# Random-feature attention: norms by logarithm and exponential, and a new order of the work on four engines

## The chip, the cores and the metric

The kernel runs on one core of a Trainium2 chip. The metric is the device time of one execution in microseconds. TensorE (PE, its weight loads PEld), VectorE (DVE), ScalarE (ACT) and GpSimd (POOL) each work through a queue of their own in order; SyncE (SP) issues all DMAs of the stages told of here. They wait for each other by semaphores.

## What is computed

The input is x of shape (32, 256, 128). A first layer is attention by random features, with a layer norm ahead, one behind, and a residual; a second is a sandwich of two blocks of window attention and a gated feed-forward, with the same norms and residual. The change lies in the first, whose core is, for 16 heads of 8 dimensions and 64 features:

```python
def _feature_map(x, rf):
    proj = jnp.einsum('bhnd,fd->bhnf', x, rf) / jnp.sqrt(jnp.float32(NUM_FEATURES))
    norm = jnp.linalg.norm(x, axis=-1, keepdims=True)
    return jnp.exp(proj - norm)
...
q_prime = _feature_map(q, random_features)
k_prime = _feature_map(k, random_features)
kv = jnp.einsum('bhnf,bhnd->bhfd', k_prime, v)
normalizer = jnp.einsum('bhnf,bhf->bhn', q_prime, k_prime.sum(axis=2))
out = jnp.einsum('bhnf,bhfd->bhnd', q_prime, kv) / (normalizer[..., None] + 1e-06)
```

All arithmetic on TensorE is in float32.

## The kernel before, in words

The order on every engine is written out by hand: a function per engine (`a_sync`, `a_pool`, `a_act`, `a_pe`, `a_dve`) issues the work of one step, and `steps` calls it for step i = -4 to 32, the middle in a loop of two steps. A step works on several of the 32 sequences at once, each in another state: sequence i+4 is loaded (`on.load`), i+3 gets its statistics (`on.pre`), i+2 is normalized and transposed (`on.next`), i+1 is projected to q and k (`on.ahead`), i gets its norms, v and key features (`on.now`), i-1 its query features, the product of keys and values and the weighted values (`on.behind`), i-2 is divided by the normalizer and projected out (`on.tail`), i-3 is normalized, added to x and normalized again for the next layer (`on.last`). In the last call of the stage, and for the two last sequences, parts of these functions are issued between the first slots of the window attention.

The way of one sequence through the part that changes: TensorE projects q and k into bank 4 (L595, `qk_ps`). ScalarE squares it into `a_sq` (L533) and copies it to `qkT` (L535, `sq`). TensorE sums the squares of each head with a matrix of ones, into bank 4 again (L570, `ss_ps`). ScalarE takes the root into `nrm` (L511, Sqrt) and GpSimd makes two masked copies of `qkT`, `qkm` (L487). VectorE joins norm and copy in two halves into `xn2` (L664), so that one product gives projection minus norm (L604 for keys into `kf_ps`, L552 for queries into `qf_ps`, both into banks 0 to 3), and ScalarE takes Exp of it: `kf` (L523), `qf` (L506). The values are projected (L588) and copied to `vaug` (L515). TensorE multiplies keys and values (L563), VectorE copies the result (`a_kvT`, L643), TensorE transposes it (L580), VectorE puts it in place (`kvb`, L655), and TensorE weighs the values and the normalizer at once (L617, `o_ps`). ScalarE adds epsilon (`a_rd`, L530), VectorE takes the reciprocal (L636) and multiplies (`a_oT`, L639), TensorE projects out (L574), VectorE adds the bias (`a_y`, L671). Three pairs of GpSimd instructions per step make 1/sqrt(variance + eps) (`inv_std`, L393 and L395) for the three layer norms; L476 adds the residual (`a_x1`), L494 makes the normalized output (`a_yo`). The normalizations on VectorE are at L417, statistics at L409 and L413.

Sqrt and Exp belong to different table sets of ScalarE, so every step has two loads, at L511 and, by a small Exp into `a_exp` placed there for it, at L519. Weights of later stages are issued by SP between steps (`late_loads`, behind the y store), and VectorE makes the masks and the scaled rotary tables in the last steps (`setup_late`, L248 and L253).

Of the kernel before, what the change touches and what calls it, by code (L numbers as in the profile page):

```python
# [22 lines left out]
P = 128  # L23
# [7 lines left out]
MASKED = -2.0 ** 100  # L31

# [49 lines left out]
def build(nc, x, w_qkv, w_out, b_out, rf, wqkv, q_scale, k_scale, wo, ln_g, ln_b, w1, b1, w2, b2, out,  # L82
# [17 lines left out]
    with ExitStack() as ctx:  # L100
# [15 lines left out]
        eps_a = sb("eps_a", [P, 1])  # L116
        tabs = sb("tabs", [P, 4, TPB, DH])
# [94 lines left out]
        def setup_gpsimd(pool):  # L212
# [5 lines left out]
            nc.gpsimd.memset(eps_a[:], EPS_A).then_inc(set_c, 1)  # L218

# [48 lines left out]
        def setup_done(eng):  # L268
            eng.wait_ge(set_done, N_SET)
            eng.wait_ge(set_c, 4)  # L270
            eng.wait_ge(w_in, n_w[0])
# [8 lines left out]
        def sa(name, shape, dt=F32):  # L280
# [187 lines left out]
        def a_pool(pool, i, on, odd=True, part=None):  # L468
# [8 lines left out]
            if on.tail and part in (None, 1):  # L477
                inv_std(pool, a_ve2[:], a_rs2[:], a_mv2[:, :, 1], A["mv2"], k + 1, A["ve2"], A["rs2"])
            if on.last and part in (None, 2):
                inv_std(pool, a_ve3[:], a_rs3[:], a_mv3[:, :, 1], A["mv3"], n + 1, A["ve3"], A["rs3"])  # L480
            if on.pre:
                inv_std(pool, a_ve[:], a_rs[:], a_mv[:, :, 1], A["mv"], i + 4, A["ve"], A["rs"])
            if on.ahead:
# [5 lines left out]
                j.then_inc(A["qkm"], 1)  # L489
            if on.last and part in (None, 3):  # L490
# [7 lines left out]
        def a_act(act, i, on, odd=True):  # L498
            p = par_of(i, odd)
            n = i - 1  # L500

            if on.behind:
                act.wait_ge(A["qf_ps"], n + 1)
                until(act, A["o_ps"], n)
                for g in range(2):
                    nc.scalar.activation(qf[:, 4 * g:4 * g + 4].rearrange("p j n -> p (j n)"), psA[g], ACT.Exp  # L506
                                         ).then_inc(A["qf"], 1)
            if on.now:
                act.wait_ge(A["ss_ps"], i + 1)
                until(act, A["xn2"], 2 * i)  # L510
                nc.scalar.activation(nrm[:], bank[4][:], ACT.Sqrt).then_inc(A["nrm"], 1)  # L511
# [5 lines left out]
                e.then_inc(A["v"], 1)  # L517
            if on.now:
                nc.scalar.activation(a_exp[:], half_neg[:, 0:1], ACT.Exp)  # L519
# [6 lines left out]

# [4 lines left out]
            if on.ahead:  # L531
                act.wait_ge(A["qk_ps"], i + 2)
                nc.scalar.activation(a_sq[:], bank[4][:], ACT.Square)  # L533
                until(act, A["qkm"], i + 1)
                nc.scalar.copy(qkT[:], bank[4][:]).then_inc(A["sq"], 1)  # L535
# [5 lines left out]
        def a_pe(pe, i, on, odd=True):  # L541
# [3 lines left out]

            if on.behind:

# [20 lines left out]
            if on.now:  # L568
                pe.wait_ge(A["sq"], i + 1)
                nc.tensor.matmul(bank[4][:], hones[:, 0:P], a_sq[:], start=True, stop=True).then_inc(A["ss_ps"], 1)  # L570
# [20 lines left out]
            if on.ahead:  # L591
                pe.wait_ge(A["xT"], i + 2)
                until(pe, A["nrm"], i + 1)
                for c in range(2):
                    m = nc.tensor.matmul(bank[4][:, c * N:(c + 1) * N], wT[:, c, :], a_xT[:, 1 - p], start=True, stop=True)  # L595
                m.then_inc(A["qk_ps"], 1)
# [31 lines left out]
        def a_dve(dve, i, on, odd=True, part=None):  # L628
# [3 lines left out]
            l = i - 3  # L632
            if on.tail and part in (None, 0):
# [5 lines left out]
                nc.vector.tensor_tensor(a_oT[:], bank[7][:, 0:N], a_rr[:], ALU.mult).then_inc(A["o"], 1)  # L639
            if on.behind:  # L640
# [3 lines left out]
            if on.pre:  # L644
                dve.wait_ge(A[f"x_in{1 - p}"], 16 * half_count(i + 3))
                until(dve, A["rs"], i + 3)
                moments(xa[:, 1 - p], a_st, A["st"])
# [11 lines left out]
            if on.now:  # L659
                dve.wait_ge(A["nrm"], i + 1)  # L660
# [49 lines left out]
        def half_count(n):  # L710

            return n // 2 + 1
# [900 lines left out]
```

## Time and profile before

| | us |
|---|---|
| median of 3 runs | 1714.16 (1713.69 to 1716.4) |
| the profiled execution | 1715.42 |
| its span, first to last instruction | 1713.6 |
| busy in the span: TensorE / VectorE / ScalarE / GpSimd | 1602.7 / 1452.1 / 1312.7 / 1173.4 |

The busy shares of the whole span, 94, 85, 77 and 68%, are means over a stage of random features, which ends near 346 us, and two blocks of window attention and feed-forward behind it. A row of the timeline merges like instructions that follow each other (x2, x32) and gives the idle time of the engine ahead of them with what ended it. In each step of the stage TensorE issues several groups of small products side by side, so its busy time is the union of their durations.

### The profile page before, as it was taken

Reading aid. Unit: us, or ns where it says so; the run is one execution under the profiler, and the core shown is the slowest. Engines: PE = TensorE matmul, PEld = TensorE weight load, DVE = VectorE, ACT = ScalarE, POOL = GpSimd, SP = SyncE. Lnnn points to the kernel's source line nnn. Section 1 sums busy time; section 2 is a strip of 40 time slices with the busy share of each in tenths; the row PEclk is TensorE's granted clock in tenths of the full one; section 3 lists DMA queues with packets and bytes.
Section 4 is the critical chain, followed back from the end, with each engine's and each line's share of the span. In section 5 each row is a group of like instructions: output and inputs, shape, how many; then the busy total and the mean of one; then the engine's idle time right before and its main releaser. Section 6 shows DMA issues by size and latency. Waiting matters only on the chain. (4 is left out here: it accounts for less than half of the span.)

```text
span 1713.6 us, 54722 instructions
## 1 busy us (share of the span) xinstructions
PE 1602.7 (94%) x18117; PEld 1100.4 (64%) x18117; DVE 1452.1 (85%) x3252; ACT 1312.7 (77%) x3620; POOL 1173.4 (68%) x1144
## 2 busy tenths in 40 slices
PE   5899989879999999999989998999999999998997
PEld 3566656546767776777766665766777676775664
DVE  4778888789999999999967768999999999996996
ACT  5889999848999999999972226999999999995221
POOL 2677777768777777777753326777777777775664
PEclk9999999989999999999999999999999999999999
DMA  3211111111111111111123321111111111113442
GB/s 112 65 46 56 55 49 52 48 47 42 44 40 40 43 34 43 46 34 43 41 63 93 94 71 33 45 42 38 43 35 41 46 34 43 44 34 87 120 122 84
DMA packets 201098, 93.80 MB, mean 55 GB/s; under 512 B 82578, under 2 KB 192060, under 8 KB 201020
## 3 DMA queue, kind: packets, MB, share of 16 engines
q1 hardware_dynamic: 201020, 92.80, 20.7%
q8 instruction: 44, 0.72, 0.2%
q14 instruction: 34, 0.28, 0.1%
HBM read 50.74 MB, written 25.23 MB: 44 GB/s over the span
## 5 line engine op out<-in xcount | busy, mean ns | idle before, releaser
L905 ACT ACTIVATE pr<-banks,nb,rr 128x128 f32<-128x128 f32 x1024 | 454.1, 457 | 22.7 <-DVE nb L974 19.1
L806 POOL TENSOR_TENSOR rr<-ss,half_neg 128x16 f32<-128x16 f32 x128 | 374.6, 2927 | 19.0 <-POOL ss L803 17.0
L823 POOL TENSOR_TENSOR pr<-pr,rl 128x512 f32<-128x512 f32 x256 | 266.9, 1043 | 100.9 <-DVE rl L936 100.9
L1281 ACT ACTIVATE f_g<-banks,b_s 128x512 f32<-128x512 f32 (+1 forms) x96 | 65.8, 685 | 202.7 <-PE banks L1365 193.5
L944 DVE TENSOR_REDUCE ss<-sq 128x16 f32<-128x1024 f32 x128 | 156.1, 1219 | 70.3 <-ACT sq L854 58.3
L905 ACT ACTIVATION_READ_ACCUMULATOR pr<-banks,nb,rr 128x1 f32 x1024 | 209.4, 205 | 0.0
L952 DVE TENSOR_REDUCE mx<-banks 128x8 f32<-128x1024 f32 x128 | 155.5, 1215 | 7.9 <-PE banks L1087 7.9
L814 POOL TENSOR_TENSOR krot<-ka,rr 128x512 f32<-128x512 f32 x128 | 134.5, 1051 | 22.0 <-POOL rr L806 11.7
L1033 PE MATMUL banks<-ident,pr 128*128 128x128 f32 x1024 | 140.7, 280 | 5.9 <-POOL pr L823 5.9
L1155 PE MATMUL banks<-pT,vt 128*64 128x64 f32 x3072 | 137.0, 224 | 0.0
L1138 PE MATMUL banks<-wo_s,oT 128*128 128x128 f32 x1024 | 136.3, 276 | 0.1
L1104 PE MATMUL banks<-wqkv_s,hT 128*128 128x512 f32 x256 | 132.6, 600 | 3.5 <-ACT hT L861 3.5
L1087 PE MATMUL banks<-kT,qT 64*64 64x128 f32 x2048 | 134.2, 271 | 0.0
L1045 PE MATMUL banks<-wqkv_s,hT 128*128 128x512 f32 x256 | 133.0, 602 | 0.8 <-ACT sq L889 0.8
L1127 PE MATMUL banks<-wqkv_s,hT 128*128 128x512 f32 x256 | 131.3, 595 | 0.0
L1033 PEld LDWEIGHTS banks<-ident,pr 128*128 128x128 f32 x1024 | 109.9, 141 | 28.3 <-issue 21.7
L1138 PEld LDWEIGHTS banks<-wo_s,oT 128*128 128x128 f32 x1024 | 125.3, 193 | 0.4 <-ACT oT L875 0.3
L960 DVE TENSOR_TENSOR ka<-m1k,m2k 128x512 f32<-128x512 f32 x128 | 123.0, 961 | 0.1
L1155 PEld LDWEIGHTS banks<-pT,vt 128*64 128x64 f32 x3072 | 117.0, 138 | 7.8 <-issue 0.3
L1087 PEld LDWEIGHTS banks<-kT,qT 64*64 64x64 f32 x2048 | 120.2, 134 | 0.0
L896 ACT COPY pT<-banks 128x512 f32<-128x512 f32 x128 | 75.0, 586 | 56.5 <-PE banks L1033 56.5
L803 POOL TENSOR_SCALAR ss<-ss 128x16 f32<-128x16 f32 x128 | 32.7, 256 | 119.4 <-DVE ss L944 119.2
(126 smaller groups left out, 4192.2 us busy)
## 6 DMA issues: line engine op xcount, KB each, us to landing
ve<-vt SPq DMA_DIRECT2D x128, 128.0 KB, 2.2
hs<-y_d SPq DMA_DIRECT2D x128, 64.0 KB, 1.9
yt<-y_d SPq DMA_DIRECT2D x64, 128.0 KB, 2.1
y_d<-yn SPq DMA_DIRECT2D x64, 128.0 KB, 2.0
f_h<-y_d SPq DMA_DIRECT2D x128, 64.0 KB, 2.0
f_y<-y_d SPq DMA_DIRECT2D x64, 128.0 KB, 2.2
xa<-in_L_attn_x SPq DMA_DIRECT2D x32, 128.0 KB, 2.1
xr<-in_L_attn_x SPq DMA_DIRECT2D x32, 128.0 KB, 2.4
```

The source lines that it names most:

```text
L806: nc.gpsimd.tensor_tensor(rr[:, r, :], ss[:, r, :], half_neg[:], ALU.pow).then_inc(T["rr"], 1)
L814: nc.gpsimd.tensor_tensor(krot[:, X.t, :].rearrange("p (h d) -> p h d", d=DH), ka[:, X.t, :].rearrange("p (h d) -> p h d", d=DH), rr[:, 2 ...
L823: nc.gpsimd.tensor_tensor(pr[:, e], pr[:, e], rl[:, e].unsqueeze(2).broadcast_to([P, UH, P]), ALU.mult).then_inc(T[("ne", "no")[e]], 1)
L905: a = nc.scalar.activation(pr[:, e, j, :], bank[e][:, j * P:(j + 1) * P], ACT.Exp, bias=nb[:, X.t, UH * e + j:UH * e + j + 1], scale=rr[:, ...
L944: nc.vector.tensor_reduce(ss[:, 2 * X.p + X.t, :], sq[:].rearrange("p (h d) -> p h d", d=DH), AX.X, ALU.add).then_inc(T["ss"], 1)
L952: nc.vector.tensor_reduce(mx[:], psA[0].rearrange("p (j k) -> p j k", k=P), AX.X, ALU.max).then_inc(T["mx"], 1)
L1033: m = nc.tensor.transpose(b[:, j * P:(j + 1) * P], src[:, j * P:(j + 1) * P], ident[:])
L1045: nc.tensor.matmul(v_bank(X)[:], hT[:, X.t, :], wqkv_s[:, l, 2 * INNER:], start=True, stop=True).then_inc(T["v_ps"], 1)
L1087: m = nc.tensor.matmul(o, q, own, start=False, stop=True, skip_group_check=True)
L1104: nc.tensor.matmul(q_bank(X)[:], hT[:, X.t, :], wqkv_s[:, l, 0:INNER], start=True, stop=True).then_inc(T["q_ps"], 1)
L1138: m = nc.tensor.matmul(bank[5][:, 0:D], oT[:, X.t, c, :], wo_s[:, l, c, :], start=(c == 0), stop=(c == 3))
L1155: m = nc.tensor.matmul(bank[4][64 * e:64 * e + 64, j * P + 64 * w:j * P + 64 * w + 64], vt[:, X.p, X.t, h, :] if w else early, pT[:, e, j, ...
```

## The change

ScalarE's root becomes two passes, Ln(s + 2^-60) and Exp(0.5 * that), with a semaphore `ln` between them. One table set that holds Ln and Exp is loaded by hand ahead of the stage, Gelu's ahead of each feed-forward, and the first again ahead of the second block; automatic loads and the small Exp go. On each engine the instructions of a step are put in a new order; their shapes stay. TensorE: the sums of squares first, then query features and key-value products, then the next sequence's projection (which waits for `ln`, not `nrm`). ScalarE: norm, qf, Square, vaug, qkT, kf, a_rd, a_xT. VectorE: reciprocal, a_oT, first half of xn2, a_kvT, second half, a_y, kvb, x statistics, and the rest as before. GpSimd: `qkm` directly behind a_x1 and ahead of the three inverse deviations. The order in SP's queue is unchanged.

The diff, cut to its core:

```diff
@@ constants, setup_gpsimd @@
+TINY = 2.0 ** -60
+LN_EXP, GELU = "natural_log_exp_and_others", "gelu_and_others"
...
+            nc.gpsimd.memset(tiny[:], TINY).then_inc(set_c, 1)
@@ a_pool @@
-            if on.tail and part in (None, 1):
-                inv_std(pool, a_ve2[:], a_rs2[:], a_mv2[:, :, 1], A["mv2"], k + 1, A["ve2"], A["rs2"])
-            if on.last and part in (None, 2):
-                inv_std(pool, a_ve3[:], a_rs3[:], a_mv3[:, :, 1], A["mv3"], n + 1, A["ve3"], A["rs3"])
-            if on.pre:
-                inv_std(pool, a_ve[:], a_rs[:], a_mv[:, :, 1], A["mv"], i + 4, A["ve"], A["rs"])
             if on.ahead:
                 pool.wait_ge(A["sq"], i + 2)
                 until(pool, A["xn2"], 2 * i + 2)
...
                 j.then_inc(A["qkm"], 1)
+            if on.tail and part in (None, 1):
+                inv_std(pool, a_ve2[:], a_rs2[:], a_mv2[:, :, 1], A["mv2"], k + 1, A["ve2"], A["rs2"])
+            if on.last and part in (None, 2):
+                inv_std(pool, a_ve3[:], a_rs3[:], a_mv3[:, :, 1], A["mv3"], n + 1, A["ve3"], A["rs3"])
+            if on.pre:
+                inv_std(pool, a_ve[:], a_rs[:], a_mv[:, :, 1], A["mv"], i + 4, A["ve"], A["rs"])
@@ a_act @@
+            if on.now:
+                act.wait_ge(A["ss_ps"], i + 1)
+                until(act, A["xn2"], 2 * i)
+                nc.scalar.activation(nrm[:], bank[4][:], ACT.Ln, bias=tiny[:, 0:1]).then_inc(A["ln"], 1)
+                act.wait_ge(A["ln"], i + 1)
+                nc.scalar.activation(nrm[:], nrm[:], ACT.Exp, scale=0.5).then_inc(A["nrm"], 1)
             if on.behind:
                 act.wait_ge(A["qf_ps"], n + 1)
...
+            if on.ahead:
+                act.wait_ge(A["qk_ps"], i + 2)
+                nc.scalar.activation(a_sq[:], bank[4][:], ACT.Square)
             if on.now:
-                act.wait_ge(A["ss_ps"], i + 1)
-                until(act, A["xn2"], 2 * i)
-                nc.scalar.activation(nrm[:], bank[4][:], ACT.Sqrt).then_inc(A["nrm"], 1)
                 act.wait_ge(A["v_ps"], i + 1)
...
+            if on.ahead:
+                until(act, A["qkm"], i + 1)
+                nc.scalar.copy(qkT[:], bank[4][:]).then_inc(A["sq"], 1)
             if on.now:
-                nc.scalar.activation(a_exp[:], half_neg[:, 0:1], ACT.Exp)
                 act.wait_ge(A["kf_ps"], i + 1)
...
-            if on.ahead:
-                act.wait_ge(A["qk_ps"], i + 2)
-                nc.scalar.activation(a_sq[:], bank[4][:], ACT.Square)
-                until(act, A["qkm"], i + 1)
-                nc.scalar.copy(qkT[:], bank[4][:]).then_inc(A["sq"], 1)
@@ a_pe @@
+            if on.now:
+                pe.wait_ge(A["sq"], i + 1)
+                nc.tensor.matmul(bank[4][:], hones[:, 0:P], a_sq[:], start=True, stop=True).then_inc(A["ss_ps"], 1)
             if on.behind:
                 pe.wait_ge(A["kf"], 2 * n + 2)
...
                 m.then_inc(A["kvT_ps"], 1)
-            if on.now:
-                pe.wait_ge(A["sq"], i + 1)
-                nc.tensor.matmul(bank[4][:], hones[:, 0:P], a_sq[:], start=True, stop=True).then_inc(A["ss_ps"], 1)
+            if on.ahead:
+                pe.wait_ge(A["xT"], i + 2)
+                until(pe, A["ln"], i + 1)
+                for c in range(2):
+                    m = nc.tensor.matmul(bank[4][:, c * N:(c + 1) * N], wT[:, c, :], a_xT[:, 1 - p], start=True, stop=True)
+                m.then_inc(A["qk_ps"], 1)
             if on.tail:
                 pe.wait_ge(A["o"], k + 1)
...
                 m.then_inc(A["v_ps"], 1)
-            if on.ahead:
-                pe.wait_ge(A["xT"], i + 2)
-                until(pe, A["nrm"], i + 1)
...
-                m.then_inc(A["qk_ps"], 1)
@@ a_dve @@
+            def bias_half(a):
+                nc.vector.scalar_tensor_tensor(out=xn2[:, p, a].rearrange("p q n -> p (q n)"), in0=nrm[:],
+                                               scalar=hones[:, P + 5 - a:P + 6 - a], in1=qkm[:, a],
+                                               op0=ALU.mult, op1=ALU.add).then_inc(A["xn2"], 1)
...
                 nc.vector.tensor_tensor(a_oT[:], bank[7][:, 0:N], a_rr[:], ALU.mult).then_inc(A["o"], 1)
+            if on.now:
+                dve.wait_ge(A["nrm"], i + 1)
+                dve.wait_ge(A["qkm"], i + 1)
+                until(dve, A["qf_ps"], i - 1)
+                bias_half(0)
             if on.behind:
                 dve.wait_ge(A["kvT_ps"], n + 1)
...
-            if on.pre:
-                dve.wait_ge(A[f"x_in{1 - p}"], 16 * half_count(i + 3))
-                until(dve, A["rs"], i + 3)
-                moments(xa[:, 1 - p], a_st, A["st"])
+            if on.now:
+                bias_half(1)
+            if on.tail and part in (None, 1):
+                dve.wait_ge(A["w_ps"], k + 1)
+                if on.last:
+                    until(dve, A["yn"], l)
+                nc.vector.tensor_tensor(a_y[:, p], bank[7][:, 0:N].rearrange("p (t d) -> p t d", d=D),
+                                        bout[:].unsqueeze(1).broadcast_to([P, TPB, D]), ALU.add).then_inc(A["y"], 1)
             if on.behind:
                 dve.wait_ge(A["kv_ps"], n + 1)
...
                 j.then_inc(A["kv"], 1)
-            if on.now:
-                dve.wait_ge(A["nrm"], i + 1)
...
+            if on.pre:
+                dve.wait_ge(A[f"x_in{1 - p}"], 16 * half_count(i + 3))
+                until(dve, A["rs"], i + 3)
+                moments(xa[:, 1 - p], a_st, A["st"])
@@ block.scalar @@
+            nc.scalar.preload_act_table_set(LN_EXP)
             setup_done(act)
...
             for l in range(L):
+                if l:
+                    nc.scalar.preload_act_table_set(LN_EXP)
                 t_slots(act, slot(l), lambda k: None, lambda k: None)
+                nc.scalar.preload_act_table_set(GELU)
                 f_steps(act, parts(l))
```

## Rows read from the trace of the kernel before

**Rows 1.** Instructions of line 511: count, ns min/median/max, first and last start
```profile
L511 ACT ACTIVATE nrm<-banks x32: 597/597/597, 21.6 to 334.4; 128x512 f32<-128x512 f32 x32
```

**Rows 2.** Busy us (and instructions) of PE, PEld, DVE, ACT, POOL; clock; DMA
```profile
100.00:300.00 200.00, 178.91 (x2626) 120.25 (x2618) 162.23 (x525) 183.49 (x283) 155.39 (x221) 1.00 0.18 53
```

**Rows 3.** Timeline (start, duration, engine, line, [idle <-releaser]): weight loads of L552
```profile
200.53 0.74 PEld L552 LDWEIGHTS banks<-xn,rfx 32*128 32x128 f32 x16 [0.17 <-ACT kf L523]
...
210.53 0.74 PEld L552 LDWEIGHTS banks<-xn,rfx 32*128 32x128 f32 x16 [0.17 <-ACT kf L523]
...
220.42 0.74 PEld L552 LDWEIGHTS banks<-xn,rfx 32*128 32x128 f32 x16 [0.17 <-ACT kf L523]
```

**Rows 4.** Timeline of one step, ScalarE
```profile
200.30 0.47 ACT L530 ACTIVATE a_rd<-banks,eps_a 128x256 f32<-128x256 f32 x1
...
201.88 1.98 ACT L506 ACTIVATE qf<-banks 128x1024 f32<-128x1024 f32 x2
...
203.87 1.28 ACT L511 ACT_TABLE_LOAD   x1
...
205.17 0.60 ACT L511 ACTIVATE nrm<-banks 128x512 f32<-128x512 f32 x1
...
206.11 1.28 ACT L519 ACT_TABLE_LOAD   x1
...
208.44 1.94 ACT L523 ACTIVATE kf<-banks 128x1024 f32<-128x1024 f32 x2 [0.83 <-PE banks L604]
```

**Rows 5.** Timeline of the same step, VectorE and GpSimd
```profile
201.04 1.75 DVE L636 RECIPROCAL a_rr<-a_rd 128x256 f32<-128x256 f32 x1
...
203.26 0.41 DVE L643 COPY a_kvT<-banks 128x256 f32<-128x256 f32 x1
...
203.90 2.04 POOL L487 TENSOR_TENSOR qkm<-qkT,hones 128x512 f32<-128x512 f32 x2
...
204.44 0.73 DVE L655 COPY kvb<-banks 64x64 f32<-64x64 f32 x4
...
206.03 1.56 DVE L664 SCALAR_TENSOR_TENSOR xn<-nrm,hones,qkm 128x512 f32<-128x512 f32 x2 [0.86 <-ACT nrm L511]
...
208.86 0.79 POOL L476 TENSOR_TENSOR a_x<-a_y,xr 128x256 f32<-128x256 f32 x1 [0.77 <-DVE a_y L417]
...
209.69 0.49 DVE L409 BATCH_NORM_STATS2 a_st<-a_x 128x6 f32<-128x128 f32 x2 [0.23 <-POOL a_x L476]
...
210.34 0.51 DVE L413 BATCH_NORM_AGGREGATE a_mv<-a_st 128x2 f32<-128x6 f32 x6 [0.16 <-DVE a_st L409]
```

**Rows 6.** Timeline of the same step, TensorE products and weight loads
```profile
202.62 1.12 PE L570 MATMUL banks<-a_sq,hones 128*128 128x512 f32 x2
...
205.91 1.10 PE L595 MATMUL banks<-a_xT,wT 128*128 128x256 f32 x4 [1.05 <-ACT nrm L511]
...
206.97 1.21 PEld L604 LDWEIGHTS banks<-rfx,xn 32*128 32x128 f32 x32 [0.36 <-DVE xn L664]
...
208.30 1.93 PE L617 MATMUL banks<-qf,kvb 128*32 128x256 f32 x32
```

**Rows 7.** Timeline of VectorE at 83 us; instructions of line 253
```profile
83.72 0.48 DVE L409 BATCH_NORM_STATS2 a_st<-xa 128x6 f32<-128x128 f32 x2 [4.09 <-DMA xa<-in_L_attn_x]
...
L253 DVE TENSOR_TENSOR ltab<-tabs,scales x8: 257/282/287, 320.6 to 330.4; 128x128 f32<-128x128 f32 x8
```

**Rows 8.** Timeline of ScalarE at the start
```profile
14.54 1.28 ACT L539 ACT_TABLE_LOAD   x1 [14.54 <-PE banks L625]
```

**Rows 9.** Line 417's a_xn (min/median/max); timeline of a_xn and yo where neighbours differ
```profile
L417 DVE TENSOR_SCALAR a_xn<-xa,a_mv,a_rs x64: 330/341/762, 13.0 to 318.5; 128x128 f32<-128x128 f32 x64
...
307.89 1.02 DVE L417 TENSOR_SCALAR a_xn<-xa,a_mv,a_rs 128x128 f32<-128x128 f32 x2
...
205.93 2.17 POOL L494 TENSOR_SCALAR a_yo<-a_x,a_mv,a_rs 128x128 f32<-128x128 f32 x2
...
341.90 1.59 POOL L494 TENSOR_SCALAR a_yo<-a_x,a_mv,a_rs 128x128 f32<-128x128 f32 x2 [0.22 <-POOL a_rs L395]
```

More of the change, by code:

```diff
@@ L116, in build @@
         eps_a = sb("eps_a", [P, 1])
+        tiny = sb("tiny", [P, 1])
         tabs = sb("tabs", [P, 4, TPB, DH])
@@ L269, in setup_done @@
             eng.wait_ge(set_done, N_SET)
-            eng.wait_ge(set_c, 4)
+            eng.wait_ge(set_c, 5)
             eng.wait_ge(w_in, n_w[0])
@@ L590, in a_pe @@
                 m.then_inc(A["v_ps"], 1)
-            if on.ahead:
-                pe.wait_ge(A["xT"], i + 2)
-                until(pe, A["nrm"], i + 1)
-                for c in range(2):
-                    m = nc.tensor.matmul(bank[4][:, c * N:(c + 1) * N], wT[:, c, :], a_xT[:, 1 - p], start=True, stop=True)
-                m.then_inc(A["qk_ps"], 1)
             if on.now:
@@ L658, in a_dve @@
                 j.then_inc(A["kv"], 1)
-            if on.now:
-                dve.wait_ge(A["nrm"], i + 1)
-                dve.wait_ge(A["qkm"], i + 1)
-                until(dve, A["qf_ps"], i - 1)
-                for a in range(2):
-                    nc.vector.scalar_tensor_tensor(out=xn2[:, p, a].rearrange("p q n -> p (q n)"), in0=nrm[:],
-                                                   scalar=hones[:, P + 5 - a:P + 6 - a], in1=qkm[:, a],
-                                                   op0=ALU.mult, op1=ALU.add).then_inc(A["xn2"], 1)
-            if on.tail and part in (None, 1):
-                dve.wait_ge(A["w_ps"], k + 1)
-                if on.last:
-                    until(dve, A["yn"], l)
-                nc.vector.tensor_tensor(a_y[:, p], bank[7][:, 0:N].rearrange("p (t d) -> p t d", d=D),
-                                        bout[:].unsqueeze(1).broadcast_to([P, TPB, D]), ALU.add).then_inc(A["y"], 1)
+            if on.pre:
+                dve.wait_ge(A[f"x_in{1 - p}"], 16 * half_count(i + 3))
+                until(dve, A["rs"], i + 3)
+                moments(xa[:, 1 - p], a_st, A["st"])
             if on.last and part in (None, 1):
```

2 rows, old and new, of the table A are left out of this document.

## The prediction

> **What bounds the kernel now.** I first look where the changed stage lies: its 32 norms start between 21.6 and 334.4 us [rows 1]. What follows, some 1370 of the 1713.6 us, is window attention and feed-forward, where the change touches only the place of three table loads; the argument is about the 32 steps. Then the busy time in the stage's steady part: the granted TensorE clock is 1.00, and no engine is full, for of 200 us TensorE is busy 178.9, ScalarE 183.5, VectorE 162.2, GpSimd 155.4 [rows 2].
>
> Next the length of a step, from the query features' products of three steps in a row [rows 3]: 200.53 to 220.42 us is two steps, 9.95 us each, or 20.1 steps in the 200 us. Per step that makes TensorE 8.90 us busy, ScalarE 9.13, VectorE 8.07, GpSimd 7.73. From the first norm to the last are 312.8 us, 31 intervals, of which 31 x 9.95 = 308.5 are plain steps and 4.3 are something else.
>
> Then the timeline of one step, engine by engine. ScalarE [rows 4] is one unbroken run from kf (208.44) through a_rd, Square, copies and qf to the table load for Sqrt and nrm; then it loads the table back and waits 0.83 us for the key features. VectorE's xn2 starts at 206.03 [rows 5]; the profile names nrm, which ended at 205.17 + 0.60 = 205.77, but the masked copy qkm on GpSimd ended last, at 203.90 + 2.04 = 205.94. So two chains end within 0.2 us of each other: ScalarE's order with a table load in it, and GpSimd's order with three inverse deviations ahead of qkm. TensorE's next projection (L595) starts 1.05 us late, behind nrm as well [rows 6]. That is the reading: a change that mends only one of the two would gain 0.2 us a step; this one moves both.
>
> **The change, part by part.**
> *Table loads.* Each step has two of 1.28 us [rows 4]; the next instruction starts about 0.02 us behind one, so a load costs its duration. Both go, with the small Exp that hid the second. Added is one more pass: Ln from PSUM, then Exp in place in SBUF, with a wait between. Neither stands in the trace. The nearest row is Sqrt on the same 128x512 tile, 0.60 us [rows 4]. The lower end for each is that 0.60; the upper end 0.94, twice a_rd, which has a bias operand and half the columns in 0.47. I take 0.65, near the row with the same tile; at 0.94 the norm loop below grows by 0.6. ScalarE's 9.13 becomes about 9.13 - 2.57 - 0.2 + 0.7 = 7.1 us. It has then over 1.4 us to spare, so where the vaug and qkT copies stand in its queue costs nothing; the spare time hides that qkT now stands behind vaug's wait for the value projection. Without it, each us of that wait would delay qkm and the next sums by one.
>
> *Masked copy early on GpSimd.* It adds no work. qkm (two instructions) goes past the three inverse deviations (six instructions); those now start behind it, up to 2.04 us later [rows 5] if the statistics are there first. Who waits for them: next step's a_y2 and x statistics on VectorE, more than 5 us into its step (below), and the store of y, behind whose wait the next x load stands in SP's queue. GpSimd at 7.73 us of work has about 0.9 us to spare in a step of 8.7.
>
> *Sums first, next projection early on TensorE.* The same instructions in another order. What goes is the wait of 1.05 us; the projection now needs Ln only, and two groups (features, key-value) lie between. TensorE's busy 8.90 us contain real waits under running matmuls: 0.36 before the key features and 0.17 before the query features [rows 3, 6]. So its own order takes between 8.37 and 8.90 us a step; I take 8.65, the middle.
>
> *VectorE.* The same instructions; xn2 is split round a_kvT and both go ahead of a_y and kvb, the x statistics behind kvb. The new wait is that a_kvT, and behind it kvb and all of TensorE's output products, now stand in line behind xn2's wait for nrm and qkm. Its 8.07 us plus two waits that stay, 0.23 for x1 and 0.16 for its own statistics [rows 5], are 8.46.
>
> So four engine sums: 7.1, 7.7, 8.46, 8.65. Next the loops through several engines, at 0.15 us a hand-over (kf ends at 208.44 + 1.94 = 210.38, the products that wait for it start at 210.53 [rows 3, 4]), Ln and Exp at 0.65, the short VectorE copies at 0.41, half an xn2 at 0.78 [rows 5]:
> - Output loop: output products 1.93, a_rd 0.47, reciprocal 1.75, a_oT 0.41, xn2 half 0.78, a_kvT 0.41, xn2 half 0.78, a_y 0.41, kvb 0.73, three hand-overs: 8.1 us [rows 4 to 6].
> - Norm loop: sums 1.12, Ln and Exp 1.30, xn2 half to kvb as before 3.11, output products and transposes 210.53 - 208.30 = 2.23, four hand-overs: 8.4 us [rows 3, 5, 6].
> - GpSimd loop: xn2 1.56, the copies to kvb 1.55, x statistics and a_y2 about 1.0, x1 0.79, qkm 2.04, three hand-overs: 7.4 us [rows 5].
>
> None exceeds 8.65, but the norm loop lies only 0.3 below, so a part of these will show. The step ends between 8.5 (VectorE and TensorE at their lower ends) and 8.9 (TensorE as recorded). I take 8.7.
>
> *What is not a plain step.* Most of the old stage's 4.3 us come from x loads. SP issues late weights behind its y store, and the next x load queues behind these: VectorE sat 4.09 us before the x statistics at 83.72 [rows 7]. In the new order these statistics stand behind kvb, at reciprocal 1.75 + 3 x 0.41 + 1.56 + 0.73 = 5.3 us into VectorE's step instead of 1.75 + 2 x 0.41 = 2.6, and GpSimd reaches its y store earlier after the statistics (qkm no longer lies between). So most of the stall should go; I keep 1 us of it (bounds 0 and 4). Against that, the masks and rotary tables (8 instructions of 0.28 us [rows 7] and a cast) fall on a VectorE that had idle time and now has nearly none: +1.5 us (0 to 2.5). At the start, the first table load of 1.28 us stood between the first transposed tile and its copy, with TensorE waiting [rows 8]; now it is loaded while inputs arrive: -1.3 us. The later loads (Gelu, back to Exp, Gelu) are as many as before and stand at the same places of ScalarE's order, where it waits for the next stage's first products: 0 (1.28 each without that cover).
>
> **Sum.** New: 31 x 8.7 + 1 + 1.5 = 272.2 us against 312.8, so -40.6; with the start -41.9. The profiled execution took 1715.4 us (span 1713.6, 1.8 around it), 1.3 above the median of the runs, 1714.2. 1714.2 - 41.9 = 1672.
>
> **Rivals.**
> *Shared-port stretch, smaller gain.* The trace shows VectorE and GpSimd slowing each other: an a_xn lasts 341 ns in the median and up to 762, and two took 1.02 us where they met x1; y's two instructions took 2.17 us beside xn2 and 1.59 beside the reciprocal [rows 9]. With both denser, such meetings are more frequent. If 0.4 to 0.9 us a step come onto VectorE, the step is 9.0 to 9.5: 31 x 0.3 to 31 x 0.8 on top, 1681 to 1697. Against it: some of this is already in the 8.07. By the Trainium skill (GPSIMD Engine Reference, Key points) GpSimd shares its SBUF interfaces with VectorE and contends with VectorE instructions that have two SBUF inputs or run in a two-port mode; the two rows agree in direction (2.17 against 1.59, 762 ns against 341).
> *Slower: GpSimd becomes the bound.* If the long GpSimd instructions (qkm 2.04, x1 0.79, y 1.59, together 4.4 us [rows 5, 9]) met VectorE all the time, they would stretch. From 9.95 - 7.73 = 2.2 us, half their length, a step is longer than before; at 1.7 times, 3.1 us more, it is 10.8, and the stage 31 x 0.85 - 1.3 - 2 = 23 us longer: 1737. Against it: y's stretch as a pair is 1.36 times, and qkm at 2.04 lay beside VectorE's copies without one.
> *The table set doesn't hold both.* If two loads a step remain, ScalarE is at 9.13 + 0.5 = 9.6 us; with the waits between, 9.6 to 9.95. The stage gains 11 to 0 us: 1703 to 1714, likeliest 1708. Against it: the load is issued once, ahead of the loop, and names one set for both.
> *Larger gain.* TensorE packs at its lower end and VectorE's two waits vanish: 8.1 to 8.4, 1653 to 1662.
>
> **How the numbers follow.** Forecast (8.5 to 8.9 a step, 1662 to 1681 with the bounds of the extras): 0.62. Smaller gain, 1681 to 1698: 0.19. Larger gain: 0.08. Loads remain: 0.05 (0.03 of it within 0.2%). GpSimd bound: 0.06. About 0.2%, 3.4 us, is what a measurement of this kernel can tell from no change. Faster 0.91, same 0.03, slower 0.06. The range is 1660 to 1698: the forecast with all its bounds and the smaller gain.
>
> **What would show it.** Norms: 32 starts of Ln some 272 us from first to last; no table load between them; ScalarE about 7 us busy a step with idle time before kf or vaug. The wait of L595 for nrm is gone and TensorE over 95% busy in the steady stretch, or VectorE without a wait over 0.3 us: one of the two must hold, or the step is set by a loop. If xn2 still waits over 0.5 us, for nrm or qkm, the norm or GpSimd loop was costed too low; if a_yo, qkm or a_xn last longer than in the rows here, the shared port decided. From the last norm to the end must stay 1713.6 - 334.4 = 1379 us within 3; if not, the seam has moved. A step over 9.3 us would make the prediction wrong.

## The result, and the profile after

| | us |
|---|---|
| before, median (in the same runs) | 1713.93 |
| after, median of 4 runs | 1666.49 (1664.15 to 1667.17) |
| ratio | 0.9722, 95% interval 0.971 to 0.9734 |
| the profiled execution after, and its span | 1664.15, 1662.4 |

The change makes the kernel 47 us faster; 1672 was forecast, with a range of 1660 to 1698. All of it lies in the stage of the random features.

The page of the changed kernel gives the busy times of the whole span; then the view of all instructions on the tile `nrm` (count, ns min/median/max, first and last start), which answers to [rows 1]; then the view of busy time in a stretch (PE, PEld, DVE, ACT, POOL, granted clock, DMA), which answers to [rows 2].

```profile
PE 1586.0 (95%) x18117; PEld 1094.6 (66%) x18117; DVE 1445.4 (87%) x3252; ACT 1250.6 (75%) x3556; POOL 1168.7 (70%) x1145
...
L508 ACT ACTIVATE nrm<-banks,tiny x32: 687/687/712, 21.1 to 283.3; 128x512 f32<-128x512 f32 x32
L510 ACT ACTIVATE nrm<-nrm x32: 629/630/632, 21.8 to 284.0; 128x512 f32<-128x512 f32 x32
...
100.00:200.00 100.00, 100.00 (x1552) 69.33 (x1554) 91.45 (x311) 84.41 (x144) 90.49 (x132) 1.00 0.22 63
```

First to last norm is 262.2 us instead of 312.8 [rows 1]: 50.6 us less. The first starts 0.5 us earlier; from the last to the end are 1662.4 - 283.3 = 1379.1 us, against 1713.6 - 334.4 = 1379.2 before. TensorE is busy 100.00 of 100 us, where it was 178.91 of 200 [rows 2]. (A busy TensorE in this view is one without an idle row; running products may still hide short waits.)

The timeline of one step, by engine (start, duration, engine, line; in brackets the idle time before it and what ended it):

```profile
188.45 0.44 PE L629 MATMUL banks<-ident,a_xn 128*128 128x128 f32 x2
188.73 1.02 PE L553 MATMUL banks<-a_sq,hones 128*128 128x512 f32 x2
...
191.77 1.13 PE L579 MATMUL banks<-a_xT,wT 128*128 128x256 f32 x4
...
193.94 1.17 PE L608 MATMUL banks<-rfx,xn 32*128 32x128 f32 x32
195.04 1.93 PE L621 MATMUL banks<-qf,kvb 128*32 128x256 f32 x32
196.91 0.44 PE L629 MATMUL banks<-ident,a_xn 128*128 128x128 f32 x2
...
189.87 0.69 ACT L508 ACTIVATE nrm<-banks,tiny 128x512 f32<-128x512 f32 x1 [0.55 <-PE banks L553]
190.59 0.63 ACT L510 ACTIVATE nrm<-nrm 128x512 f32<-128x512 f32 x1
...
194.05 0.43 ACT L524 COPY vaug<-banks 128x128 f32<-128x128 f32 x2 [0.51 <-PE banks L598]
...
191.88 0.74 DVE L639 SCALAR_TENSOR_TENSOR xn<-nrm,hones,qkm 128x512 f32<-128x512 f32 x1
...
192.87 0.74 DVE L639 SCALAR_TENSOR_TENSOR xn<-nrm,hones,qkm 128x512 f32<-128x512 f32 x1
...
193.86 0.72 DVE L674 COPY kvb<-banks 64x64 f32<-64x64 f32 x4
...
196.74 0.49 DVE L413 BATCH_NORM_STATS2 a_st<-a_x 128x6 f32<-128x128 f32 x2 [0.23 <-POOL a_x L480]
...
196.67 2.03 POOL L485 TENSOR_TENSOR qkm<-qkT,hones 128x512 f32<-128x512 f32 x2
```

A step is 196.91 - 188.45 = 8.46 us (8.45 in the mean), where it was 9.95 [rows 3]. None of TensorE's groups has an idle time in brackets; the projection (L579) starts right behind the key-value products, where it had waited 1.05 us [rows 6]. `xn2` does not wait in this step (0.86 in [rows 5]): Exp ended at 190.59 + 0.63 = 191.22, and VectorE comes to it at 191.88. ScalarE, which had one wait of 0.83 us [rows 4], now waits three times, 0.55 us for the sums, 0.51 for v, and 0.21 ahead of kf.

### The profile page after: what moved, and what is told of

Read it like the earlier page. It is cut to its first block and busy times, and to the rows that moved or that the text cites. A ratio compares the mean times of both kernels' runs of the same rounds, so it can differ in the third digit from the quotient of the medians.

```text
span 1662.4 us, 54648 instructions
## 1 busy us (share of the span) xinstructions
PE 1586.0 (95%) x18117; PEld 1094.6 (66%) x18117; DVE 1445.4 (87%) x3252; ACT 1250.6 (75%) x3556; POOL 1168.7 (70%) x1145
```

## The experiments

Each kernel here differs by a little from the kernel before or from the changed kernel, and the text says from which. Ratios are to the kernel before in the same runs; a step length is the distance of two kf passes in the steady part, or the mean over first to last norm where so said.

**The tables alone.** The kernel before with Ln, Exp and one table set, and every old order.

```diff
-                nc.scalar.activation(nrm[:], bank[4][:], ACT.Sqrt).then_inc(A["nrm"], 1)
-                nc.scalar.activation(a_exp[:], half_neg[:, 0:1], ACT.Exp)
+                nc.scalar.activation(nrm[:], bank[4][:], ACT.Ln, bias=tiny[:, 0:1]).then_inc(A["ln"], 1)
+                act.wait_ge(A["ln"], i + 1)
+                nc.scalar.activation(nrm[:], nrm[:], ACT.Exp, scale=0.5).then_inc(A["nrm"], 1)
...
+            nc.scalar.preload_act_table_set(LN_EXP)
```

> The kernel before with the logarithm and exponential and one table set, every order as before. Theory of two chains: the masked copy, behind three inverse deviations on GpSimd, ended 0.17 us after the norm, so it now sets xn2 alone; a step takes 9.75 to 9.95 us (before 9.95), the kernel 1706 to 1713 us. Rival, the loads alone: the norm ends earlier by the load of 1.28 and the root of 0.60, less 0.72 and 0.63 for the two passes, so 0.53 us a step: 9.42, 1697 us.

Measured: 1711.36 us, ratio 0.9992 (0.9979 to 1.0005). No difference that can be told, though some 2.1 us of ScalarE's step are gone (71.25 us busy of the 100 from 100 to 200 us, 7.1 a step instead of 9.13). The timeline of its step:

```profile
190.42 0.63 ACT L517 ACTIVATE nrm<-nrm 128x512 f32<-128x512 f32 x1
...
194.14 1.94 ACT L528 ACTIVATE kf<-banks 128x1024 f32<-128x1024 f32 x2 [2.77 <-PE banks L609]
...
189.62 2.04 POOL L491 TENSOR_TENSOR qkm<-qkT,hones 128x512 f32<-128x512 f32 x2
...
191.74 1.55 DVE L669 SCALAR_TENSOR_TENSOR xn<-nrm,hones,qkm 128x512 f32<-128x512 f32 x2 [0.73 <-ACT nrm L517]
```

The norm is ready at 190.42 + 0.63 = 191.05, but `xn2` starts at 191.74: behind `qkm`, which ends at 189.62 + 2.04 = 191.66. (The row names nrm as releaser, which had long been done.) Nearly all that ScalarE saved turns into its wait for the key features, 2.77 us instead of 0.83 [rows 4]. This is the two-chain reading, seen on the chip.

**The orders alone.** The changed kernel with Sqrt and the two loads a step.

```diff
-                nc.scalar.activation(nrm[:], bank[4][:], ACT.Ln, bias=tiny[:, 0:1]).then_inc(A["ln"], 1)
...
+                nc.scalar.activation(nrm[:], bank[4][:], ACT.Sqrt).then_inc(A["nrm"], 1)
+                nc.scalar.activation(a_exp[:], half_neg[:, 0:1], ACT.Exp)
```

> The changed kernel with the root again and its two table loads in each step, all new orders kept. Two chains: the orders take the loads off the chain that waits for products, and ScalarE's own work of 9.13 us a step becomes the bound: 9.2 to 9.4 us a step, 1691 to 1697 us. Rival, the loads alone: orders bring nothing while the loads stay, 9.8 to 10 us, 1710 to 1714 us.

Measured: 1697.19 us, ratio 0.9907 (0.9882 to 0.9931). Steps of 9.73 us, above the 9.2 to 9.4 expected. ScalarE's timeline, with one row of TensorE:

```profile
192.62 1.28 ACT L508 ACT_TABLE_LOAD   x1 [0.53 <-PE banks L552]
193.91 0.60 ACT L508 ACTIVATE nrm<-banks 128x512 f32<-128x512 f32 x1
194.52 1.28 ACT L509 ACT_TABLE_LOAD   x1
...
197.98 1.17 PE L607 MATMUL banks<-rfx,xn 32*128 32x128 f32 x32 [1.12 <-ACT qf L514]
...
202.35 1.28 ACT L508 ACT_TABLE_LOAD   x1 [0.53 <-PE banks L552]
```

ScalarE has one wait left in its 9.73 us, 0.53 for the sums. It does not set the step alone: TensorE waits 1.12 us for qf ahead of the key features, and the next sums come behind those in TensorE's queue. The loop is closed: 5.36 us from the load (192.62) to the key features (197.98) on ScalarE, 4.37 from there to the next load (202.35) on TensorE, together the step. So 0.6 us come from the tables alone, 14.8 from the orders alone, and 47.4 from both: the one is worth nothing that can be told, and the other a third, until both are done.

**GpSimd's old order back.** The changed kernel with the three inverse deviations ahead of the masked copy again.

```diff
@@ a_pool @@
+            if on.tail and part in (None, 1):
+                inv_std(pool, a_ve2[:], a_rs2[:], a_mv2[:, :, 1], A["mv2"], k + 1, A["ve2"], A["rs2"])
...
             if on.ahead:
                 pool.wait_ge(A["sq"], i + 2)
...
                 j.then_inc(A["qkm"], 1)
-            if on.tail and part in (None, 1):
-                inv_std(pool, a_ve2[:], a_rs2[:], a_mv2[:, :, 1], A["mv2"], k + 1, A["ve2"], A["rs2"])
...
```

> The changed kernel with GpSimd's old order: the three inverse deviations ahead of the masked copy. Two chains: xn2 stands now ahead of the whole output path and waits for the copy; loop xn2 to the statistics 5.6 us, deviations 3.0, copy 2.0, hand-overs 0.4: 11.0 us a step, slower than before, 1747 us. Rival, the loads alone: GpSimd's order is worth little, 8.45 to 8.7 us a step, 1666 to 1675 us.

Measured: 1743.69 us, ratio 1.0176 (1.0149 to 1.0204). It is 1.8% slower than the kernel before. The wait is where it was expected (the granted clock is 0.93 in the mean of 95 to 260 us, which the expectation did not count):

```profile
192.53 2.04 POOL L491 TENSOR_TENSOR qkm<-qkT,hones 128x512 f32<-128x512 f32 x2
...
194.66 0.89 DVE L639 SCALAR_TENSOR_TENSOR xn<-nrm,hones,qkm 128x512 f32<-128x512 f32 x1 [2.68 <-POOL qkm L491]
```

**GpSimd's new order in the kernel before.** The tables-alone kernel with the masked copy ahead of the inverse deviations.

```diff
@@ a_pool @@
+            if on.ahead:
+                pool.wait_ge(A["sq"], i + 2)
...
             if on.tail and part in (None, 1):
                 inv_std(pool, a_ve2[:], a_rs2[:], a_mv2[:, :, 1], A["mv2"], k + 1, A["ve2"], A["rs2"])
...
```

> The kernel before with the table change and GpSimd's new order only. Two chains, with the order of the others in it: the deviations end 3.0 us later in the step (2.04 for the copy, 0.95 until its input is there), the x statistics wait for them ahead of kvb and xn2 on VectorE, xn2 starts 2.0 us later: about 12 us a step, 1776 us. Rival: with loads gone and the copy early both chains are short, and a step takes 9 to 9.4 us, 1685 to 1697 us.

Measured: 1805.58 us, ratio 1.0527 (1.0493 to 1.0561): slower, and by more than expected. Steps of 13.67 us.

```profile
196.56 2.04 POOL L485 TENSOR_TENSOR qkm<-qkT,hones 128x512 f32<-128x512 f32 x2 [3.89 <-ACT qkT L540]
...
201.70 0.49 DVE L413 BATCH_NORM_STATS2 a_st<-xa 128x6 f32<-128x128 f32 x2 [3.54 <-POOL a_rs L399]
...
189.99 1.58 PE L609 MATMUL banks<-rfx,xn 32*128 32x128 f32 x32 [2.56 <-DVE xn L669]
191.50 3.37 PE L622 MATMUL banks<-qf,kvb 128*32 128x256 f32 x32
...
191.70:193.50 1.80, 1.80 (x20) 0.79 (x17) 1.31 (x7) 1.80 (x2) 0.81 (x1) 0.50 0.07 18
```

In ScalarE's old order qkT is copied behind a_rd, which needs the output products. GpSimd now stands 3.89 us for it with the deviations queued behind, VectorE stands 3.54 us for these, and kvb, xn2 and the output products queue behind VectorE: a closed loop through four engines. Most of the excess over the expected 12 us goes with the clock: behind its own idle time of 2.56 us TensorE was granted 0.50 (the last row's clock column, 1.2 GHz), and the output products take 3.37 us instead of 1.93.

**TensorE's old order back.** The changed kernel with the sums behind the key-value products and the projection behind v.

```diff
@@ a_pe @@
-            if on.now:
-                pe.wait_ge(A["sq"], i + 1)
-                nc.tensor.matmul(bank[4][:], hones[:, 0:P], a_sq[:], start=True, stop=True).then_inc(A["ss_ps"], 1)
             if on.behind:
                 pe.wait_ge(A["kf"], 2 * n + 2)
...
+            if on.now:
+                pe.wait_ge(A["sq"], i + 1)
+                nc.tensor.matmul(bank[4][:], hones[:, 0:P], a_sq[:], start=True, stop=True).then_inc(A["ss_ps"], 1)
             if on.tail:
...
```

> The changed kernel with TensorE's old order alone: the sums of squares again behind the query features and the key-value products, the next projection again behind the value projection; every other engine keeps the new order. Theory (sums first matters): the two groups that again stand between the Square and the norm take 1.15 and 1.08 us, 2.1 us from start to start, and the norm loop that was summed to 8.4 us for the new order becomes about 10.5: step 9.5 to 10.6 us, 1697 to 1733 us, with xn2 or the key-value copy behind it waiting for the norm. Rival (with the table loads gone ScalarE has 1.3 us to spare and TensorE's old order would do as well): step 8.45 to 8.7, 1664 to 1675 us.

Measured: 1760.83 us, ratio 1.0263 (1.0246 to 1.028); the norms span 356.8 us, 11.5 a step.

```profile
193.78 0.69 ACT L508 ACTIVATE nrm<-banks,tiny 128x512 f32<-128x512 f32 x1 [2.76 <-PE banks L574]
...
195.16 0.75 DVE L639 SCALAR_TENSOR_TENSOR xn<-nrm,hones,qkm 128x512 f32<-128x512 f32 x1 [2.10 <-ACT nrm L510]
195.83 0.42 DVE L658 COPY a_kvT<-banks 128x256 f32<-128x256 f32 x1
...
196.30 0.44 PE L584 MATMUL banks<-ident,a_kvT 128*128 128x128 f32 x2 [2.20 <-DVE a_kvT L658]
```

The waits stand where the theory put them, but it was too mild: TensorE's own work is part of this loop. It waits 2.20 us for a_kvT, which queues behind xn2, which waits for the norm. With 8.45 of work that is 10.65; the rest, up to 11.5, comes with further waits and a granted clock of 0.95 in the mean of 95 to 260 us, and was not taken apart.

**VectorE's old order back.** The changed kernel with both halves of `xn2` behind the key-value copies and the x statistics ahead of kvb.

```diff
@@ a_dve @@
-            if on.now:
-                dve.wait_ge(A["nrm"], i + 1)
...
-                bias_half(0)
...
                 j.then_inc(A["kv"], 1)
+            if on.now:
+                dve.wait_ge(A["nrm"], i + 1)
...
+                bias_half(0)
+                bias_half(1)
...
```

> The changed kernel with VectorE's old order alone: both halves of xn2 in one place behind the key-value copies, the x statistics ahead of kvb. Theory (VectorE's order is needed): a loop then runs kvb 0.73, xn2 half 0.88, key features 1.17, output products 1.93, a_rd 0.47, reciprocal 1.75, a_oT 0.42, output projection 0.61, transposes 0.38 and back to kvb, with six hand-overs of 0.15 us 9.2 to 9.9 us: step 9.2 to 10.2, 1687 to 1720 us. Rival (TensorE sets the step whatever VectorE's order): step 8.45, 1664 to 1670 us.

Measured: 1710.43 us, ratio 0.9979 (0.997 to 0.9989), steps of 9.90: nearly all of the gain is gone.

```profile
194.06 1.39 PE L608 MATMUL banks<-rfx,xn 32*128 32x128 f32 x32 [1.16 <-DVE xn L639]
```

TensorE waits at the key features for xn2. Taking back one engine's order (ScalarE's was not tried alone) costs 44 us or more; the gain belongs to the set.

**What sets the step now: four loads changed by a little.** The changed kernel with, in turn, half of TensorE's weighted values, half of VectorE's reciprocal, one more sum on TensorE, one more copy on VectorE.

```diff
-                    for r in range(2):
+                    for r in range(1):
...
-                nc.vector.reciprocal(a_rr[:], a_rd[:]).then_inc(A["rr"], 1)
+                nc.vector.reciprocal(a_rr[:, 0:P], a_rd[:, 0:P]).then_inc(A["rr"], 1)
...
+                nc.tensor.matmul(bank[4][:], hones[:, 0:P], a_sq[:], start=True, stop=True)
...
+                nc.vector.tensor_copy(scr[:], bank[5][:, 0:N])
```

> The changed kernel with half of the weighted-values products left out (L621 issues 16 instead of 32 weight loads and products; the output is not the reference's). In the changed kernel's trace the 32 take 1.93 us of a TensorE step of 8.45 us without an idle row, so TensorE would need 7.5 us. Theory (TensorE sets the step, and VectorE with its handovers to GpSimd is close behind: 7.73 us busy, and waits of 0.23 us on the residual sum and 0.16 to 0.25 us on its own statistics that do not shrink): step 8.1 to 8.35 us, 1655 to 1663 us. Rival A (TensorE alone sets it, the others have room): step 7.5 to 7.8, 1637 to 1646 us. Rival B (a loop over VectorE and GpSimd sets it already, TensorE only fills it): step 8.45, 1664 to 1668 us.

> The changed kernel with VectorE's reciprocal over 128 of the 256 columns, used for both blocks (the output is not the reference's). VectorE's reciprocal of 128x256 takes 1.75 us in the changed kernel's trace, so about 0.85 us a step fall away on VectorE. Theory (TensorE sets the step): no change, step 8.45, within 0.2% of the changed kernel, 1664 to 1668 us. Rival B (a loop over VectorE and GpSimd sets it): step 8.0 or less, 1652 us or less.

> The changed kernel with the sums-of-squares product (L553: one load, 512 columns) done twice, with the same result. Theory (TensorE sets the step and has no idle row): the second product's own time is added, 0.2 us at 0.4 ns a column and up to 1.02 us as the first one's row reads, with the products of the same form elsewhere nearest to 0.25: the step grows by all of it, and the growth of TensorE's busy time in a step equals that of the step. Rival B (another loop sets it): a growth under 0.2 us leaves the step at 8.45.

> The changed kernel with one more copy of the output product (128x256) into a scratch tile on VectorE in every step: about 0.41 us busy, some 0.33 us from start to start as the copy on L657 has it, since neighbours overlap. Theory (TensorE sets the step, VectorE is 0.1 to 0.4 us behind it): the step grows by 0 to 0.25 us, 1665 to 1675 us. Rival B (VectorE's loop sets it): it grows by the whole 0.33 us or more, 1677 us or more. If it does not grow at all, VectorE has over 0.3 us of room.

| | median us | ratio (interval) | step us |
|---|---|---|---|
| the change | 1666.49 | 0.9722 (0.971 to 0.9734) | 8.45 |
| TensorE lighter | 1663.55 | 0.9702 (0.9681 to 0.9723) | 8.03 and 8.61 in turn |
| VectorE lighter | 1663.65 | 0.9705 (0.9683 to 0.9727) | 8.45 |
| TensorE heavier | 1689.76 | 0.986 (0.9841 to 0.988) | 9.31 |
| VectorE heavier | 1670.84 | 0.9748 (0.9728 to 0.9768) | 8.45 and 8.85 in turn |

The busy time in a stretch of, in this order, TensorE lighter, VectorE lighter, TensorE heavier:

```profile
95.00:260.00 165.00, 158.64 (x2268) 107.49 (x2264) 151.91 (x517) 141.23 (x240) 152.50 (x220) 1.00 0.22 64
```
```profile
95.00:260.00 165.00, 165.00 (x2534) 114.27 (x2527) 136.85 (x507) 139.89 (x235) 152.78 (x217) 1.00 0.22 64
```
```profile
95.00:260.00 165.00, 165.00 (x2370) 111.25 (x2362) 138.36 (x462) 127.59 (x214) 136.23 (x196) 1.00 0.19 55
```

One sum more on TensorE lengthens the step by 9.31 - 8.45 = 0.86 us, and TensorE stays at 165 of 165; 0.8 us less on VectorE change nothing. So TensorE sets the step. (The added sum lies in the norm loop too, so its cost alone would fit a loop as well. The rows speak against that: in the changed kernel kvb ends at 193.86 + 0.72 = 194.58 and the output products start 0.46 us later, at 195.04; with the sum added that gap is 0.51. Neither waits for the loop.) But 0.86 us less on TensorE (1.07 us of weighted values instead of 1.93) bring only 0.13 us in the mean (8.32), and TensorE then waits for VectorE:

```profile
186.62 0.44 PE L629 MATMUL banks<-ident,a_xn 128*128 128x128 f32 x2 [0.33 <-DVE a_xn L421]
```

And 0.33 us more on VectorE cost 0.2 us a step: VectorE's chain is 0.13 us behind TensorE. The readings fit one another.

**Both bounds cut.** This follows from the last four: a version with less on both engines.

```diff
-        a_sq = sa("a_sq", [P, 2 * N])
+        a_sq = sa("a_sq", [P, 2 * N], BF16)
...
+                nc.tensor.matmul(bank[4][:], hones_b[:], a_sq[:], start=True, stop=True).then_inc(A["ss_ps"], 1)
...
+                nc.scalar.activation(a_rd[:], bank[7][:, N:2 * N], ACT.Ln, bias=eps_a[:, 0:1]).then_inc(A["rd"], 1)
+                act.wait_ge(A["rd"], n + 1)
+                until(act, A["o"], n)
+                nc.scalar.activation(a_rr[:], a_rd[:], ACT.Exp, scale=-1.0).then_inc(A["rr"], 1)
...
-                nc.vector.reciprocal(a_rr[:], a_rd[:]).then_inc(A["rr"], 1)
```

> The changed kernel with both of the close bounds cut, as a candidate for a faster kernel: the squares are written as bfloat16 and summed with bfloat16 ones (so the norms carry the rounding of the squares; the rest is unchanged), which takes most of the 0.86 us off TensorE that one more sum cost; and 1/x comes from ScalarE as exp(-ln x), which takes the reciprocal of 1.75 us off VectorE and adds some 0.5 us to ScalarE. TensorE then needs about 7.8 us, VectorE about 6.5 with its waits, ScalarE 7.6 with waits of 0.7, GpSimd 7.65 with waits of 0.4. Theory (TensorE set the step with VectorE's chain close behind, GpSimd and ScalarE next): step 7.9 to 8.3 us, 1650 to 1662 us. Rival (GpSimd's and VectorE's meetings set it whatever is cut): step 8.3 to 8.45, 1662 to 1667 us.

Measured: 1653.53 us, ratio 0.9643 (0.9627 to 0.9659): faster than both kernels. Steps of 7.88 and 8.28 us in turn.

```profile
95.00:260.00 165.00, 162.27 (x2634) 116.35 (x2635) 126.00 (x511) 152.54 (x267) 159.77 (x226) 1.00 0.22 64
...
196.91 0.44 PE L633 MATMUL banks<-ident,a_xn 128*128 128x128 f32 x2 [0.20 <-DVE a_xn L423]
197.37 0.39 PE L557 MATMUL banks<-a_sq,hones_b 128*128 128x512 bf16 x1
```

The sum takes 0.39 us instead of 1.02 and is one instruction instead of two. GpSimd is now at 159.77 of 165. This kernel rounds the squares, which the change doesn't, so the two are not like for like.

**The residual sum from GpSimd to VectorE.** The kernel just shown, with one more move.

```diff
@@ a_pool @@
-                nc.gpsimd.tensor_tensor(a_x1[:, 1 - p], a_y2[:], xr[:, 1 - p], ALU.add).then_inc(A["x1"], 1)
@@ a_dve, ahead of the statistics of x1 @@
+                nc.vector.tensor_tensor(a_x1[:, 1 - p], a_y2[:], xr[:, 1 - p], ALU.add).then_inc(A["x1"], 1)
```

> The kernel of the run before (both bounds cut) with the residual sum (L482 there, 0.72 us) moved from GpSimd to VectorE. In that run GpSimd had no idle row left, 159.8 of 165 us busy, and steps of 7.88 and 8.28 us took turns, while VectorE was busy 126.0 of 165. Theory (GpSimd had become the bound there): steps of 7.8 to 7.9, TensorE's own sum, 5 to 9 us less than the run before, 1645 to 1649 us. Rival (the meetings of VectorE and GpSimd set it: more of VectorE's work stretches GpSimd's): 1651 to 1656 us.

Measured: 1670.62 us, ratio 0.9751 (0.9729 to 0.9773): 17 us slower, past both expectations. The timeline says why:

```profile
188.55 2.19 DVE L423 TENSOR_SCALAR a_xn<-xa,a_mv,a_rs 128x128 f32<-128x128 f32 x2
...
188.61 2.04 POOL L482 TENSOR_TENSOR qkm<-qkT,hones 128x512 f32<-128x512 f32 x2
```

The pair a_xn takes 2.19 us, where it took some 0.75 in the kernel just shown and 0.60 in the changed kernel. It starts with qkm and ends with it (190.74 and 190.65). The residual sum had stood ahead of qkm in GpSimd's queue and so kept it back until a_xn was through. With it gone the two meet in every step of the steady part, TensorE waits up to 0.8 us for a_xn, and the steps are 8.63 and 8.78 us in turn. By the Trainium skill (SBUF — State Buffer, SBUF: two separate sides) the port pair that VectorE and GpSimd share is an exclusive lock held for a whole instruction. These two rows agree as to the length: a_xn is as long as qkm, and qkm keeps the 2.04 us it has elsewhere. By the same section the instruction that starts first gets the pair; a_xn's row starts 0.06 us ahead of qkm's and is yet the one that waits, so that part is not shown here. Whether GpSimd alone had set the step in the kernel before this one stays open, since the move put this wait in its place.

## Why the prediction was right, and where it was not

*The bound before, two chains within 0.2 us.* Right, and shown: with the tables alone `xn2` still starts behind qkm, and nothing that can be told is gained.

*Table loads and the two passes.* Ln and Exp, put at 0.65 each, took 0.69 and 0.63, so 1.32 against 1.30. ScalarE was put at 7.1 us, and 84.41 of 100 us are 7.13 a step.

*Step length.* Put at 8.7, within 8.5 to 8.9; it is 8.45, just under. The term that was mis-sized is TensorE's own order, "between 8.37 and 8.90", of which the middle was taken: with no wait left it is 8.45, near the end that counted every hidden wait as gone, and the experiments show that it sets the step. The second term is VectorE, 8.46 with its two waits. Its busy time fell from 8.07 to 7.73, though the instructions are the same; between 100 and 250 us the mean of a half of xn2 fell from 816 to 743 ns, which is 0.15 of the 0.34, and the rest was not traced. By the experiments VectorE's chain needs 8.32 with its waits, so it lies behind TensorE's 8.45 and not beside it. The 0.05 us added for the loops did not show. Together 31 x 0.25 = 7.8 us of the miss.

*What is not a plain step.* Put at 2.5 us; 262.2 - 31 x 8.45 = 0.2 were found. The stall for the x load shrank to one wait, about as forecast in kind:

```profile
76.66 0.49 DVE L413 BATCH_NORM_STATS2 a_st<-xa 128x6 f32<-128x128 f32 x2 [1.87 <-DMA xa<-in_L_attn_x]
```

It was 4.09 [rows 7]; the step with it takes 9.50 from Ln to Ln, 1.05 more than a plain one. The last two, with masks and rotary tables, are longer too (8.64 and 8.81). Left out of the sum were the first two, while the output side has nothing to do: 7.14 and 8.03, together 1.7 less than two plain steps, which pays for both.

*The start.* Put at -1.3 us, found -0.5. The load did leave the path:

```profile
0.73 1.28 ACT L1522 ACT_TABLE_LOAD   x1 [0.73 <-PEq L1615]
...
15.28 0.37 ACT L544 COPY a_xT<-banks 128x256 f32<-128x256 f32 x1 [13.27 <-PE banks L629]
...
8.54 1.09 PE L267 MATMUL banks<-ident,wq_raw 128*128 128x128 f32 x4 [8.54 <-DMA bout<-in_L_attn_b_out]
...
14.51 0.66 PE L629 MATMUL banks<-ident,a_xn 128*128 128x128 f32 x2 [4.58 <-DVE a_xn L421]
```

The copy of the first transposed tile starts 0.11 us behind it (14.51 + 0.66 = 15.17, then 15.28), where the load stood between [rows 8]. But the inputs came later in this execution: the first product waits until 8.54 us for a DMA, and in the kernel before until 7.80:

```profile
7.80 1.08 PE L263 MATMUL banks<-ident,wq_raw 128*128 128x128 f32 x4 [7.80 <-DMA bout<-in_L_attn_b_out]
```

From the first product to the first norm are 21.61 - 7.80 = 13.81 us before and 21.06 - 8.54 = 12.52 after, 1.29 less. In the eight other kernels with the one table set and the same sums this distance is 12.52 or 12.53, with the orders alone, which keep the load, 13.81. So the term is right, and the inputs, 0.74 us later in this execution, hid more than half of it.

*Balance.* Forecast 31 x 8.7 + 2.5 = 272.2, found 262.2: 10 us more gain than forecast, 7.8 from the step and 2.3 from the rest. The start gave back 0.8, which leaves 9.2 us between forecast and trace. The profiled execution lies 2.3 below the median of its kernel, and that of before lay 1.3 above its own, so that 5.5 us of miss are left between 1672 and 1666.5. (The stated 1662 to 1681 for the forecast are a little off: with 8.5 to 8.9 and the bounds of the extras the terms give 1663 to 1682.)

*Masked copy early.* "It adds no work" is right, and the loop was rightly found open in the new order. What the prediction did not say is that this edit by itself would be a loss: with the old ScalarE order it costs 94 us more than the tables alone, because qkT comes late there. The sentence that the place of the vaug and qkT copies "costs nothing" is thus not true of every place in ScalarE's queue; other places within the new order were not tried.

*The rivals.* The shared port was to stretch VectorE by 0.4 to 0.9 us a step; it did not. The view of costliest groups between 100 and 250 us (busy us and mean ns of one) shows that the meetings moved rather than grew:

```profile
L399 POOL TENSOR_TENSOR a_rs<-a_ve,half_neg 128x2 f32<-128x2 f32 x53 | 41.9, 791 | 4.4
...
L498 POOL TENSOR_SCALAR a_yo<-a_x,a_mv,a_rs 128x128 f32<-128x128 f32 x36 | 28.9, 809 | 0.1
```

The timeline shows one deviation that starts just ahead of half an xn2 and one that starts just behind it:

```profile
192.78 0.71 POOL L399 TENSOR_TENSOR a_rs<-a_ve,half_neg 128x2 f32<-128x2 f32 x1
...
199.91 0.74 DVE L639 SCALAR_TENSOR_TENSOR xn<-nrm,hones,qkm 128x512 f32<-128x512 f32 x1
200.00 1.22 POOL L399 TENSOR_TENSOR a_rs<-a_ve,half_neg 128x2 f32<-128x2 f32 x1
```

y's two instructions, 2.17 us beside xn2 [rows 9], are at twice 0.81; the inverse deviations now meet xn2 instead. The first one above starts 0.09 us ahead of the half of xn2 at 192.87 and keeps the usual 0.71; the second starts 0.09 behind and takes 1.22. From 60 to 275 us it is so each time: the twelve that start up to 0.14 us behind take 1.17 us or more, those that start ahead 0.71. GpSimd's 7.65 us are within 0.1 of before. The mechanism is real, as the last run shows with 2.19 for 0.60; it was the order that kept qkm from a_xn, and the prediction had no term for that. GpSimd as the bound, and a table set that holds only one of the two functions, did not come about: no load stands between the norms. The larger gain (8.1 to 8.4) came closer than its chance of 0.08 says.

*The tests named.* Missed: first to last Ln, 262 instead of 272. Held: no load between norms, ScalarE near 7 us with waits ahead of vaug and kf, no wait at the projection, TensorE over 95% busy, xn2 without a wait, 1379 us behind the last norm. Half held: a_yo is shorter, but the deviations are longer than any in the rows of before.

## What to carry to other kernels

Where two chains end together at one instruction, cost the edits as a set and not as a sum: here 0.6 and 14.8 us alone are 47.4 us together, and taking GpSimd's, TensorE's or VectorE's order out of the set gives 44 us or more back. For an engine that will have no waits left, this case says to take the lower end of its order, that is, its busy time without the waits that running products hide, and then ask how far behind the next engine is: 0.13 us here, so that a cut of 0.86 us on the bound was worth 0.13. Before moving work between VectorE and GpSimd, look at which pairs of instructions the queue had kept apart.

## What was not expected of the hardware

A VectorE pass over SBUF (a_xn, tensor by two per-partition scalars) beside GpSimd's qkm took 2.19 us for a pair instead of 0.60, that is, all of qkm's 2.04 us; the stretched pair in [rows 9] had taken 1.02. Which of two instructions starts first can decide the price: a deviation 0.09 us ahead of half an xn2 took 0.71 us, one 0.09 behind it 1.22. And where TensorE idled 2.56 us in a step (GpSimd's new order in the kernel before), it was granted 0.50 of its clock in a stretch behind (191.7 to 193.5 us), so that this wait was paid for a second time, with 1.44 us on the output products.
